# An expert stage whose operands are turned by DMA instead of TensorE, with two scatter-additions under way

## What was changed

The gathered rows and the hidden vectors are split into fp16 halves before they are turned, and one transposing DMA per tile and kind, issued on the SP queue, turns both halves at once. TensorE does only the products. The new buffers of the inputs lie where the split weights of the first stage were. Two semaphores take turns for the additions: addition i waits for addition i-2, and also for i-1 where the tile begins a new expert or lies past the filled tiles (`add_need`, worked out in the routing). GpSimd, not SP, now passes on that expert weights have landed.

```diff
-XR, YR = 4, 8
+XR, YR, HR = 4, 8, 4
...
+            def turn_slots(i):
+                sp.wait_ge(*e_xlo.at(i + 1))
+                need(sp, e_up, i - XR + 1)
+                sp.dma_start_transpose(out=xt[i % XR][:], in_=xs[i % XR][:]).then_inc(*e_xt[i % XR].one)
+            def turn_hidden(i):
+                sp.wait_ge(*e_hlo.at(i + 1))
+                need(sp, e_dn, i - HR + 1)
+                sp.dma_start_transpose(out=htr[i % HR][:], in_=hs[i % 2][:]).then_inc(*e_ht[i % HR].one)
-            landed(0)
             sp.wait_ge(*w_st.at(2 * E))
             for e in range(EARLY, E):
                 load_expert(e)
-            landed(1)
+            for i in range(XR):
+                turn_slots(i)
             mix_io(NB + 1)
-            for e in range(2, E):
-                landed(e)
+            for i in range(NT):
+                turn_hidden(i)
+                if i + XR < NT:
+                    turn_slots(i + XR)
...
             def add_slots(i):
                 pool.wait_ge(*e_y.at(i + 1))
-                if i:
-                    pool.wait_ge(*e_add.at(i))
+                if i >= 2:
+                    pool.wait_ge(*e_add[i % 2].at(i // 2))
                     pool.sem_inc(e_added.sem, 1)
+                if i in (1, 2):
+                    pool.wait_ge(*e_add[(i - 1) % 2].at(1))
+                if i >= 3:
+                    so_far = pool.value_load(add_need[0:1, i:i + 1], min_val=16, max_val=16 * (NT // 2 + 2))
+                    pool.wait_ge(e_add[(i - 1) % 2].sem, so_far)
+                    alone(pool)
                 pool.indirect_dma_start(out=out, out_offset=rows_of(slot_to, i), in_=yb[i % YR][:], in_offset=None,
-                                        compute_op=ALU.add).then_inc(*e_add.one)
+                                        compute_op=ALU.add).then_inc(*e_add[i % 2].one)
...
+            for e in range(E):
+                pool.wait_ge(*e_w[e].at(2))
+                pool.sem_inc(e_here.sem, 1)
...
+                act.activation(xs[i % XR][:, 0:H], xg[i % XR][:], ACT.Copy, scale=XS).then_inc(*e_xhi.one)
...
+                act.activation(hs[i % 2][:, 0:F], hh[i % 2][:], ACT.Copy).then_inc(*e_hhi.one)
...
+                dve.scalar_tensor_tensor(xs[i % XR][:, H:2 * H], xg[i % XR][:], XS, xs[i % XR][:, 0:H], ALU.mult,
+                                         ALU.subtract).then_inc(*e_xlo.one)
...
+                dve.tensor_tensor(hs[i % 2][:, F:2 * F], hh[i % 2][:], hs[i % 2][:, 0:F],
+                                  ALU.subtract).then_inc(*e_hlo.one)
...
             def step_pe(i, v, left, check=False):
-                if left >= 4:
-                    turn_slots(i + 4, v + 4)
                 down(i, v, off_down)
-                if left >= 1:
-                    turn_hidden(i + 1, v + 1)
                 if left >= 3:
                     up(i + 3, v + 3, off_up, need)
```

More of the change, by code:

```diff
@@ L48 @@
 CHUNKS = ((0, WO), (WCR, WSPLIT))
-N_CONST = 15
+N_CONST = 16
 R_EXP = (11, 20)
@@ L107, in build @@
         tile_off = tensor("tile_off", [P, NT], I32)
+        add_need = tensor("add_need", [P, NT], I32)
+        by_pair = tensor("by_pair", [P, (NT + 3) // 2, 2], F32)
         blank_at = here()
@@ L178, in build @@
         whi = tensor("whi", [P, WSPLIT], F32R)
+        wlo_at = here()
         wlo = tensor("wlo", [P, WSPLIT], F32R)
@@ L197, in build @@
         place[0] = late
-        xthi = [tensor(f"xthi{u}", [P, H], F16) for u in range(2)]
-        xtlo = [tensor(f"xtlo{u}", [P, H], F16) for u in range(2)]
+        xs = [tensor_at(f"xs{v}", [P, 2 * H], F16, whi_at + v * 4 * H) for v in range(XR)]
+        xt = [tensor_at(f"xt{v}", [P, 2 * HC, P], F16, wlo_at + v * 4 * H) for v in range(XR)]
+        assert XR * H <= WO
         sa = [tensor(f"sa{u}", [P, F], F32) for u in range(2)]
         hh = [tensor(f"hh{u}", [P, F], F32) for u in range(2)]
-        hthi = [tensor(f"hthi{u}", [P, F], F16) for u in range(2)]
-        htlo = [tensor(f"htlo{u}", [P, F], F16) for u in range(2)]
+        hs = [tensor(f"hs{u}", [P, 2 * F], F16) for u in range(2)]
+        htr = [tensor(f"htr{v}", [P, 2 * (F // P), P], F16) for v in range(HR)]
         yb = [tensor(f"yb{v}", [P, H], F32) for v in range(YR)]
@@ L274, in build @@
         e_g = [D(f"e_g{v}") for v in range(XR)]
-        e_xtp = Signal("e_xtp", XR)
-        e_xthi, e_xtlo = Signal("e_xthi"), Signal("e_xtlo", 1)
-        e_up = Signal("e_up", 2)
+        e_xhi, e_xlo = Signal("e_xhi"), Signal("e_xlo")
+        e_xt = [D(f"e_xt{v}") for v in range(XR)]
+        e_up = Signal("e_up")
         e_sa = Signal("e_sa")
         e_h = Signal("e_h", 2)
[L280 to L285, removed]
+        e_hhi, e_hlo = Signal("e_hhi"), Signal("e_hlo")
+        e_ht = [D(f"e_ht{v}") for v in range(HR)]
+        e_dn = Signal("e_dn")
+        e_y = Signal("e_y", 4)
+        UP = ((2, 3), (4, 5))
+        DOWN = (6, 7, 0, 1)
+        e_add = [D(f"e_add{k}") for k in range(2)]
         e_added = Signal("e_added", YR)
@@ L403, in _ @@
                 mix_io(p)
-            def landed(e):
-                sp.wait_ge(*e_w[e].at(2))
-                sp.sem_inc(e_here.sem, 1)
-            landed(0)
             sp.wait_ge(*w_st.at(2 * E))
@@ L434, in _ @@
             for t, pattern, base, by in ((tokid, [[P, NJ]], 1, 1), (spare, [[0, 1]], T + 1, 1),
-                                         (tile0, [[P, NT]], 0, 0), (down, [[-1, E]], E, 0)):
+                                         (tile0, [[P, NT]], 0, 0), (by_pair, [[16, (NT + 3) // 2], [0, 2]], 0, 0), (down, [[-1, E]], E, 0)):
                 pool.iota(t[:], pattern=pattern, base=base, channel_multiplier=by,
@@ L517, in gather_slots @@
             def gather_slots(i):
-                pool.wait_ge(*e_xtp.at(i - XR + 1))
+                need(pool, e_xlo, i - XR + 1)
                 pool.indirect_dma_start(out=xg[i % XR][:], out_offset=None, in_=xn_d,
@@ L541, in _ @@
                     gather_slots(i + AHEAD)
-            pool.wait_ge(*e_add.at(NT))
+            for k in range(2):
+                pool.wait_ge(*e_add[k].at((NT + 1 - k) // 2))
         @block.scalar
         def _(act):
-            credit(act, e_hthi)
+            credit(act, e_y)
             def weights_high(i):
@@ L697, in expert_squares, with x_act @@
                                ACT.Square).then_inc(*w_sq.one)
+            def x_act(i):
+                act.wait_ge(*e_g[i % XR].at(i // XR + 1))
+                if i >= XR:
+                    act.wait_ge(*e_xt[i % XR].at(i // XR))
+                act.activation(xs[i % XR][:, 0:H], xg[i % XR][:], ACT.Copy, scale=XS).then_inc(*e_xhi.one)
             def expert_high(e, k):
@@ L818, in _ @@
                     expert_high(e, 2)
+                if p == NB:
+                    for i in range(XR):
+                        x_act(i)
                 if p == NB - 2:
@@ L831, in _ @@
                     receptance(n)
[L833 to L841, removed]
-                act.wait_ge(*e_up.at(i + 1))
-                act.wait_ge(*e_h.at(i - 1))
-                act.activation(sa[u][:], ps[:, 3 - 2 * u, :], ACT.Silu,
-                               scale=unx[:, bass.ds(i, 1)]).then_inc(*e_sa.one)
@@ L847, in hidden_act, with silu_act @@
[L847 to L853, removed]
+            def silu_act(i):
+                act.wait_ge(*e_up.at(i + 1))
+                need(act, e_h, i - 1)
+                act.activation(sa[i % 2][:], ps[:, UP[i % 2][0], :], ACT.Silu, scale=unx[:, i:i + 1]).then_inc(*e_sa.one)
@@ L855, in y_act, with hidden_act @@
+            def hidden_act(i):
+                act.wait_ge(*e_h.at(i + 1))
+                if i >= 2:
+                    act.wait_ge(*e_ht[(i - 2) % HR].at((i - 2) // HR + 1))
+                act.activation(hs[i % 2][:, 0:F], hh[i % 2][:], ACT.Copy).then_inc(*e_hhi.one)
+            def y_act(i):
                 act.wait_ge(*e_dn.at(i + 1))
                 act.wait_ge(*e_added.at(i - YR + 1))
-                act.activation(yb[v][:], ps[:, 7, 0:H], ACT.Copy, scale=uny[:, bass.ds(i, 1)]).then_inc(*e_y.one)
@@ L859, in step_act @@
-            def step_act(i, v, left):
-                if left >= 4:
-                    x_act(i + 4, v + 4)
-                y_act(i, v)
-                if left >= 1:
-                    hidden_act(i + 1, v + 1)
-                if left >= 3:
-                    silu_act(i + 3, v + 3)
-            act.wait_ge(*r_ready.at(1))
[L869 to L875, removed]
@@ L876, in _ @@
-            silu_act(2, 2)
-            tiles(act, step_act)
+                act.activation(yb[i % YR][:], ps[:, DOWN[i % 4], 0:H], ACT.Copy,
+                               scale=uny[:, i:i + 1]).then_inc(*e_y.one)
+            act.wait_ge(*r_ready.at(1))
+            for i in range(NT + 3):
+                if i >= 3:
+                    y_act(i - 3)
+                if i < NT:
+                    silu_act(i)
+                if i + XR < NT:
+                    x_act(i + XR)
+                if i < NT:
```

(62 more changed lines are left out.)

## The program it belongs to

```python
x  = L0_attn_x
xn = layernorm(x)
out = x + attn(xn)
for e in range(8):
    w_e = sum(multiplier * (top2_idx == e))        # gain of expert e for each token
    h = silu(xn @ w1[e].T) * (xn @ w3[e].T)        # 512 hidden values
    out = out + w_e[:, None] * (h @ w2[e].T)
```

## The kernel as it stood

| | before |
|---|---|
| time, median of 3 runs (lowest to highest) | 763.0 us (762.4 to 763.17) |
| profiled execution: time, span | 761.93 us, 760.1 us |
| first up product starts | 410.92 us |
| 425 to 730 us: busy PE / DVE / ACT / POOL | 303.38 / 117.13 / 127.39 / 167.45 of 305 us |
| 425 to 730 us: granted TensorE clock, DMA share | 1.00, 0.35 |
| addition, issue to landing, median | 3.8 us |
| gather, issue to landing, median | 2.8 us |

### Its profile

One profiled execution on the slowest core, in us unless ns is written; L12 is line 12 of the kernel. 1 busy time (PEld: TensorE's weight loads), 2 busy tenths in 40 slices (PEclk: granted clock), 3 DMA queues, 4 the chain that ended last, 5 costly groups with the idle time before them and its releaser, 6 DMA issues. The chain is left out here.

```text
span 760.1 us, 12560 instructions
## 1 busy us (share of the span) xinstructions
PE 709.8 (93%) x3700; PEld 474.0 (62%) x3701; DVE 430.9 (57%) x757; ACT 387.6 (51%) x617; POOL 304.6 (40%) x292
## 2 busy tenths in 40 slices
PE   2899999999999999999997999999999999999980
PEld 2555667667677776767663666666666666666650
DVE  6899698777878577674942333433343333434330
ACT  3666775857767574754451344444444444444430
POOL 5342000000048786812001355555555555555532
PEclk9899999999999999999999999999999999999996
DMA  9634005041330605142499433333333333333431
GB/s 321 217 99 160 2 31 197 25 194 56 124 125 22 229 2 194 57 170 84 166 376 363 113 58 58 61 56 54 59 58 56 55 55 56 56 55 55 56 40 22
DMA packets 42835, 80.52 MB, mean 106 GB/s; under 512 B 5968, under 2 KB 34896, under 8 KB 41520
## 3 DMA queue, kind: packets, MB, share of 16 engines
q1 hardware_dynamic: 26832, 61.23, 22.0%
q0 software_dynamic: 15680, 18.69, 15.4%
q10 hardware_dynamic: 288, 0.15, 0.1%
HBM read 49.51 MB, written 30.55 MB: 105 GB/s over the span
## 5 line engine op out<-in xcount | busy, mean ns | idle before, releaser
L528 POOL DMA_INDIRECT out<-yb,slot_to x71 | 112.6, 1586 | 142.8 <-issue 94.5
L1680 PE MATMUL ps<-ew,xthi 128*128 x568 | 145.8, 379 | 1.5 <-DVE xtlo L1224 1.3
L1368 DVE SCALAR_TENSOR_TENSOR hh<-ps,gsc,sa 128x512 f32<-128x512 f32 x71 | 53.3, 751 | 153.1 <-ACT sa L844 148.8
L844 ACT ACTIVATE sa<-ps,unx 128x512 f32<-128x512 f32 x71 | 48.8, 688 | 147.4 <-PE ps L1680 147.4
L1540 PE MATMUL ps<-sk,wval 128*128 128x512 f32 x256 | 114.9, 592 | 0.0
L519 POOL DMA_INDIRECT xg<-xn_scratch,slot_from x71 | 70.0, 986 | 79.8 <-PE ps L1452 61.5
L1700 PE MATMUL ps<-ew,hthi 128*128 x568 | 97.2, 273 | 3.0 <-DVE htlo L1375 3.0
L1680 PEld LDWEIGHTS ps<-ew,xthi 128*128 128x128 f16 x568 | 55.5, 98 | 53.0 <-issue 2.2
L491 POOL DMA_INDIRECT slot_scratch<-pay,slot x64 | 78.6, 1228 | 23.7 <-issue 19.5
L1680 PE MATMUL ps<-ew,xtlo 128*128 x284 | 84.5, 379 | 0.0
L1540 PEld LDWEIGHTS ps<-sk,wval 128*128 128x128 f32 x256 | 47.7, 190 | 49.0 <-issue 46.0
(11 more groups left out here) (187 smaller groups left out, 1225.2 us busy)
## 6 DMA issues: line engine op xcount, KB each, us to landing
stage<-wexp_in SPq DMA_DIRECT2D x8, 1536.0 KB, 9.7
ew<-ew_scratch SPq DMA_DIRECT2D x16, 768.0 KB, 10.9
ew_scratch<-ehi SPq DMA_DIRECT2D x8, 768.0 KB, 6.0
ew_scratch<-elo SPq DMA_DIRECT2D x8, 768.0 KB, 7.4
x<-x_in SPq DMA_DIRECT2D x8, 512.0 KB, 6.1
xx<-x_in SPq DMA_DIRECT2D x8, 512.0 KB, 3.9
out<-xx SPq DMA_DIRECT2D x8, 512.0 KB, 3.0
xn_scratch<-xq SPq DMA_DIRECT2D x6, 512.0 KB, 3.1
```

The source lines that it names most:

```text
L528: pool.indirect_dma_start(out=out, out_offset=rows_of(slot_to, i), in_=yb[i % YR][:], in_offset=None, compute_op=ALU.add).then_inc(*e_add.one)
L844: act.activation(sa[u][:], ps[:, 3 - 2 * u, :], ACT.Silu, scale=unx[:, bass.ds(i, 1)]).then_inc(*e_sa.one)
L1368: dve.scalar_tensor_tensor(hh[u][:], ps[:, 4 - 2 * u, :], gsc[:, bass.ds(i, 1)], sa[u][:], ALU.mult, ALU.mult).then_inc(*e_h.one)
L1680: last = pe.matmul(ps[:, bank, :], t[u][:, c * P:(c + 1) * P], ew[:, bass.ds(off + (part + w + c * F), F)], start=(c == 0 and n == 0), sto ...
```

## Expected

Per tile, the DMA engines (4.0 us) stood just above TensorE (3.90 us), taken as 4.1 us. Start 420 + 71 tiles 291 + tail 11 = 722 us, with some waits 725 us; range 704 to 825 us.

## Measured

Change in run time: +27.0%.

The changed kernel takes 968.91 us (median of 4 runs, 967.75 to 970.06) against 762.7 us before: a ratio of 1.2703, with a 95% interval from 1.2681 to 1.2725. The profiled execution spans 966.0 us against 760.1.

The account below looks back on a forecast made before the run.

Parts of the forecast that it names:

- TensorE's share: Expert stage, per tile: the change removes 0.66 us of TensorE work from 4.56 us, leaving 3.90 us.
- The DMA engines' load: Expert stage, per tile: 1.6 us as before plus 2.4 us for the added transposes, 4.0 us in all.
- the sum of 722 us: Whole kernel: first up product near 420 us, 291 us of tiles, 11 us after the last product.
- the pace per tile: Steady expert stage: 4.1 us per tile, just above the DMA engines' 4.0 us, over 71 tiles 291 us.
- GpSimd just keeping up: Expert stage, per tile: GpSimd needs about 1.59 + 0.99 us of issuing and 1 us of small steps.
- Waits were put at 3 us: Whole kernel: some waits for late transposes raise the sum from 722 to 725 us.
- The price of the transposing DMAs: Two added transposing DMAs per tile, 0.13 and 0.26 MB, cost the same per byte as before: 2.4 us.
- The way to the slower side: Expert stage: transposing DMAs cost more per byte or hidden vectors return late; 5.5 us per tile, 821 us; slower 0.38.
- Two additions under way: Output additions in the expert stage: two at once, no longer each waiting for the one before.
- a limit near 4.56 us: Output additions before the change: after the last product they start 4.56 us apart, each waiting for the one before.
- The start: First up product: near 420 us instead of 410.92, as input transposes stand behind the last weight loads on the SP queue.
- The tail: After the last product: about 11 us instead of 17, since no additions pile up.

## Review

### Why the prediction was wrong

The forecast was 725 us, between 704 and 825, faster being likelier than slower. The kernel before took 762.7 us, the changed one 968.91.

**The main cause is a closed ring through ScalarE and GpSimd, not the transposing DMAs.** The change moved ScalarE's copy of the gathered rows of tile i+4 into the same step as its scaling of tile i-3. GpSimd issues the gather of i+4 right behind the addition of i-3, which waits for that scaling. ScalarE works in order, so a whole round must pass in each tile: gather 2.8 us, copy and hidden split 0.9, scaling 0.4, GpSimd's steps up to the addition 1.5, addition 1.6, step to the next gather 0.3, together 7.5 us in one round of the chain of waits and 7.6 to 7.7 in the next three, against a pace of 7.58 us per tile. Issuing the gathers one tile sooner, and nothing else, brought the kernel from 968.91 to 773.68 us; three tiles sooner, to 743.21 us, 2.5% under the kernel before.

**TensorE's share was right.** Its turns of inputs and hidden vectors are gone, and with the gathers three tiles sooner the pace was 4.10 us per tile by the count of silu instructions and 4.16 by their starts, against the 4.1 us of the forecast, and TensorE was busy for 240.19 of 250 us. The DMA engines' load came out as 4.0 us partly by luck: the transposing DMAs took 2.29 us of it where 2.4 was forecast, the gathers and additions 1.70 where 1.6 was. Even so that kernel is later than the sum of 722 us: it starts the products 5 us later than forecast, needs 10 us more for them and has a tail 4 us longer.

**The step that failed is the pace per tile.** It was taken as the largest load of one engine (products 3.90 us, DMA engines 4.0 us, GpSimd just keeping up). Waits were put at 3 us for the whole kernel (722 to 725 us), as waits for late transposing DMAs, and the path from an addition through the next gather back to ScalarE was left out. A largest load is the pace only where no loop of waits takes longer per tile. The changed kernel ran at 7.58 us with TensorE busy for 159.56 of 250 us and the DMA engines for 49%.

**The price of the transposing DMAs was right.** The forecast gave them the gathers' price per byte, 2.4 us of all DMA engines per tile. Measured with the gathers three tiles sooner: 55.9% of 250 us over 61 tiles, 2.29 us; in the changed kernel, 26.9% of 400 us over 52 tiles, 2.07 us. They land 3.2 to 3.3 us after issue in the changed kernel. The 55.9% of 250 us moved 23.64 MB, which is 169 GB/s of busy time. The Trainium skill, page "DMA: Bandwidth & Descriptors", section "Latency and other measured facts", gives transposing DMAs an effective 261 GB/s with a non-contiguous middle dimension, and about 350 to 400 GB/s in the contiguous case. The measurement is well under both, and it decides.

**The way to the slower side was named wrongly.** It was to be a costly transposing DMA, or hidden vectors that come back late, at 5.5 us per tile and 821 us. They did come late: TensorE waited 147 us for them between 500 and 900 us. But that wait is where the ring shows, not where it closes. With the hidden split put ahead of the copy that waits for the gather, those waits fell to 95.5 us, 59.9 us in which the up products waited for VectorE to have read the earlier ones came in their place, and the kernel took 987.34 us in one run, no faster.

**Two additions under way were no gain at this pace.** The forecast counted them as freeing the stage from a limit near 4.56 us. In the ring, the reading of the count that permits the second one stands on the path: with one addition under way and no such reading, the changed kernel took 947.66 us in one run, 21 us less. Whether two are needed where the gathers are issued three tiles sooner was not tried; there, GpSimd still waited 65.6 us out of 250 for earlier additions.

**The start was nearly right.** Forecast for the first up product: about 420 us; measured 423.28 (410.92 before), since by the trace the first four transposing DMAs stand behind the last weight loads on the SP queue: the first is issued at 414.05 us, and they land a median of 8.2 us after issue instead of 3.3. The later start is 12.4 us of the loss.

**The tail was taken too short.** From the end of the last product to the end it is 966.0 - 951.2 = 14.8 us, against 17.4 before and 11 forecast. The last additions still start 4.4 us apart, each waiting for the one before; the change itself keeps that wait for tiles past the filled ones.

In sum, from the spans: start +12.4 us, products from first to last +196.1 us (527.9 against 331.8), tail -2.6 us: +205.9 us. The middle term is the one that was mis-sized: 71 x 4.1 = 291 us forecast, 527.9 us measured.

### What to carry to other kernels

When a stage is re-ordered, write down for each in-order engine what stands in one step, and follow every wait back until it meets the same engine again; count the steps in between. A ring of length L that spans n tiles sets a pace of at least L / n, whatever the loads say: here 7.5 to 7.7 us over one tile at a pace of 7.58, and 9.14 us over two with the gathers one tile sooner, at 4.55. So a prefetch distance is measured from the step that lets the gather go to the step where its data is used, and it shrinks unseen when either moves: the distance of 7 stayed as it was, but the slack fell from three tiles to none. In the profile, an engine that waits for an old, fast transfer in every tile, with no engine full, is the sign; the wait of the bottleneck engine may point elsewhere.

### What the runs showed of the hardware

- A transposing DMA of 0.13 or 0.26 MB holds the SP queue for about 1.23 us in either size and lands 3.2 to 3.3 us after issue (medians of the changed kernel from 500 to 900 us). With the gathers three tiles sooner and the DMA engines 98% busy, the hidden one still landed in a median of 3.6 us. Behind the weight loads, from 414 us on, four of the smaller kind held the queue for 8.36 us and landed a median of 8.2 us after issue.
- Per busy time of the DMA engines, with the gathers three tiles sooner, the transposing DMAs moved 169 GB/s, and the indirect gathers and additions 15.61 MB / (0.416 x 250 us) = 150 GB/s. In the changed kernel, with the DMA engines half idle, the transposing DMAs moved 20.46 MB in 26.9% of 400 us, 190 GB/s. From 410 to 423 us of the changed kernel, mostly weight loads, all DMAs together moved 306 GB/s at a share of 0.88, or 348. The Trainium skill, page "Advanced Engine Details and Errata", section "X-Bar Transpose (TRN2)", says that transposing DMAs are as fast as regular ones. Against the weight loads that isn't so here (169 to 190 against 348 GB/s); they were no slower than the gathers and additions.
- The granted TensorE clock was 1.00 before, 0.50 (the 1.2 GHz level) from 410 to 423 us while TensorE stood idle, and 0.89 on average from 450 to 700 us in the changed kernel, where it was busy for 159.56 of 250 us. An up matmul took 426 ns on average there from 500 to 900 us, instead of 379 before. With the gathers one or three tiles sooner the clock from 450 to 700 us was 1.00 again: the loss of clock followed the waits and wasn't their cause.
